# One final sum on GpSimd, weights doubled by one transfer each, residuals batch by batch, two store queues and new orders

## What was changed

The final sum of the third sparse batch (`fin.2`) is done on GpSimd, by six products and two additions. Three weights or biases that stand twice in SBUF (`we`, `b64`, `wm`) are loaded by one transfer each, with a source that is read twice, where there were two; `row_be` is now issued ahead of `wm`. `ar` works on one batch at a time, and its first piece stands ahead of `a2.0`. Of the last sparse and the last dense batch's three stores, the second and third are issued by ScalarE. All five orders are new, and `WARM` has four entries where it had six.

```diff
 PE_ORDER = """
-w.0:0 a1.0:0 w.1:1 a2.0:0 a2.1:1 ar.0:2 ar.1:3 a3.0:2 a3.1:3 a1.1:1 cb.0:0 w.2:4 a2.2:1 a2.3:4 bf.0:0 a1.2:5
...
-D2.19:3 D2.20:0 D1.45:4 D1.46:5 D1.47:1 D2.21:4 D2.22:0 D2.23:1
+w.0:0 a1.0:0 ar.0:1 a2.0:0 a2.1:2 ar.1:3 a3.0:1 a3.1:3 a1.1:2 cb.0:0 a1.2:4 a2.2:2 a2.3:5 ft.0:4 bf.0:0 w.1:6
...
+a4.3:6 a7.0:3 a7.1:2 a5.1:6 w.2:3 hr.0:6 hr.1:0 a6.2:2 a4.4:0 a6.3:6 a3.6:7 a3.7:1 w.3:3 b1.0:5 a4.5:3 b1.1:0
...
+D2.19:4 D1.45:5 D2.20:3 D1.46:4 D1.47:5 D2.21:7 D2.22:3 D2.23:5
...
 DVE_ORDER = """
...
-da.15 da.16 da.17 da.18 fin.0 fin.1 fin.2 da.19 da.20 fin.3 da.21 da.22 da.23 fin.4
...
+da.15 da.16 da.17 fin.0 da.18 fin.1 da.19 fin.3 da.20 fin.4 da.21 da.22 da.23
...
 POOL_ORDER = """
...
-so.23 so.24 so.25 so.26 so.27 so.28 so.29 so.30 so.31 so.32 so.33 so.34 so.35 so.36
+so.23 so.24 so.25 so.26 so.27 so.28 so.29 so.30 so.31 so.32 so.33 so.34 so.35 so.36 fin.2
...
 SP_ORDER = """
...
-lw.29 lx.31 lw.30 lx.32 lx.33 lw.31 lx.34 lw.32 lx.35 lw.33 lx.36 lw.34 lw.35 od.0 lw.36 yl.0 yl.1 yl.2 yl.3
-od.1 yl.4 out.0 out.1 out.2 out.3 od.2 out.4
...
+lx.30 lw.30 lx.31 lx.32 lx.33 lw.31 lw.32 lw.33 lx.34 lw.34 lx.35 lx.36 lw.35 lw.36 yl.0 od.0 yl.1 yl.2 od.1
+yl.3 yl.4 out.0 out.1 out.2 out.3 out.4 od.2
 """
+LAST = [("out", NS - 1), ("od", len(DENSE) - 1)]
...
-WARM = (7, 3, 2, 1, 4, 2)
+WARM = (7, 1, 8, 1)
...
+        def twice(ap):
+
+            return ap.unsqueeze(0).broadcast_to([2, *ap.shape])
+
+        def fin_of(n):
+
+            if ("fin", n) in ON_POOL:
+                return "op", sum(("fin", m) in ON_POOL for m in range(n + 1))
+            return "ob", sum(("fin", m) not in ON_POOL for m in range(n + 1))
...
+        def store(eng, name, n, first, end):
+            if name == "out":
+                wait(eng, *fin_of(n))
+                b = SPARSE[n]
+            else:
+                wait(eng, "da", E * (n + 1))
+                b = DENSE[n]
+            to = out[b, 0:TP - 1, :].rearrange("(p j) d -> p (j d)", j=NJ)
+            parts = [(to[lo:hi], h2[lo:hi, b, :]) for lo, hi in (SPLIT[0], (SPLIT[0][1], P - 1))]
+            parts.append((out[b, TP - 1:TP, :], h2[P - 1:P, b, 0:D]))
+            for dst, src in parts[first:end]:
+                eng.dma_start(dst, src).then_inc(s_out, 16)
...
-            for s in range(2):
-                sp.dma_start(we_d[HALF[s], :], we).then_inc(S["we"], 16)
+            sp.dma_start(we_d[:], twice(we)).then_inc(S["we"], 16)
...
-                        wait(sp, "ob", n - YG + 1)
+                        wait(sp, *fin_of(n - YG))
...
+                    store(sp, name, n, 0, 1 if (name, n) in LAST else 3)
...
+                if name == "fin":
+                    pool.wait_ge(s_yl[n % YG], 32 * (n // YG + 1))
+                    k, b = fin_of(n)[1] - 1, SPARSE[n]
+                    wait(pool, "op", k)
+                    w = w_top[:, b // 2, :, :].rearrange("p s (j b) -> p s j b", b=2)
+                    for s in range(2):
+                        for j in range(NJ):
+                            last = pool.tensor_scalar(prod[:, s, j, :], flat(yg[:, n % YG, s, :])[j],
+                                                      w[:, s, j, b % 2:b % 2 + 1], None, ALU.mult)
+                    last.then_inc(S["prod"], 1)
+                    wait(pool, "prod", 2 * k + 1)
+                    pool.tensor_tensor(prod[:, 0, :, :], prod[:, 0, :, :], prod[:, 1, :, :], ALU.add).then_inc(S["prod"], 1)
+                    wait(pool, "prod", 2 * k + 2)
+                    v = h2[:, b, :].rearrange("p (j d) -> p j d", j=NJ)
+                    pool.tensor_tensor(v, v, prod[:, 0, :, :], ALU.add).then_inc(S["op"], 1)
...
-            for s in range(2):
-                act.dma_start(bias64[HALF[s], 0:4], b64).then_inc(S["b64"], 16)
-            for s in range(2):
-                act.dma_start(wm_d[HALF[s], :, :], wm).then_inc(S["wm"], 16)
+            act.dma_start(bias64[:, 0:4], twice(b64)).then_inc(S["b64"], 16)
+            act.dma_start(row_be[:], b_rows[:, 0:D].broadcast_to([P, D])).then_inc(S["rows"], 16)
+            act.dma_start(wm_d[:], twice(wm))\
+                .then_inc(S["wm"], 16)
             act.wait_ge(S["ident"], 4)
             act.activation(tiny[:], ident[0:1, 0:1], ACT.Silu)
-            act.dma_start(row_be[:], b_rows[:, 0:D].broadcast_to([P, D])).then_inc(S["rows"], 16)
...
+            for name, n in LAST:
+                store(act, name, n, 1, 3)
...
-                if name == "ar" and s == 1:
+                if name == "ar":
 
                     pe.wait_ge(s_xt[b], 16)
-                    if n == 1:
+                    if n == 0:
                         pe.wait_ge(S["rows"], 16)
                         pe.wait_ge(S["init"], 1)
-                    fs = [claim(name, n - 1, nth("n1", n - 1)), claim(name, n, nth("n1", n))]
...
+                    f = claim(name, n, nth("n1", n))
...
```

More of the change, by code:

```diff
@@ L86 @@
-L2.27:1 T.31:0 L1.29:2 D1.32:5 D1.33:6 L2.28:2 T.32:7 L2.29:3 L1.30:1 D1.34:2 L1.31:0 T.33:4 D2.14:1 L2.30:0
-L1.32:5 T.34:4 L1.33:6 T.35:0 L2.31:3 L1.34:4 L2.32:5 D1.35:3 L2.33:0 T.36:5 L2.34:4 L1.35:1 D1.36:5 L1.36:4
-D1.37:1 L2.35:0 L2.36:4 D2.15:3 D1.38:4 D2.16:0 D1.39:3 D2.17:5 D1.40:0 D2.18:4 D1.41:5 D1.42:3 D1.43:0 D1.44:4
-D2.19:3 D2.20:0 D1.45:4 D1.46:5 D1.47:1 D2.21:4 D2.22:0 D2.23:1
+w.0:0 a1.0:0 ar.0:1 a2.0:0 a2.1:2 ar.1:3 a3.0:1 a3.1:3 a1.1:2 cb.0:0 a1.2:4 a2.2:2 a2.3:5 ft.0:4 bf.0:0 w.1:6
@@ new lines @@
+a4.0:1 a3.2:5 a3.3:2 a4.1:3 a2.4:0 a2.5:6 a5.0:3 a1.3:5 a6.0:3 a6.1:2 a3.4:6 a3.5:0 a4.2:4 fn.0:5 a2.6:1 a2.7:7
+a4.3:6 a7.0:3 a7.1:2 a5.1:6 w.2:3 hr.0:6 hr.1:0 a6.2:2 a4.4:0 a6.3:6 a3.6:7 a3.7:1 w.3:3 b1.0:5 a4.5:3 b1.1:0
+bq.0:5 bq.1:0 sc0.0:5 sc1.0:7 sc2.0:2 sc0.1:0 sc1.1:1 sc2.1:5 a7.2:7 pt0.0:2 pt1.0:4 pt2.0:3 a7.3:6 a5.2:0
+at.0:2 a4.6:1 pt0.1:5 hr.2:6 pt1.1:3 pt2.1:0 a6.4:5 hr.3:2 at.1:0 a4.7:1 a6.5:6 b1.2:1 a5.3:3 a7.4:5 bq.2:1
+a6.6:3 sc0.2:1 sc1.2:2 sc2.2:0 b1.3:4 h1.0:7 h1.1:1 bq.3:4 pt0.2:0 pt1.2:2 pt2.2:5 sc0.3:4 sc1.3:0 sc2.3:7
@@ new lines @@
+a7.5:6 g1.0:1 at.2:4 pt0.3:1 pt1.3:7 pt2.3:0 hr.4:6 g2.0:1 at.3:0 hr.5:1 a6.7:6 D1.0:4 h1.2:7 b1.4:0 bq.4:0
+D1.1:1 h1.3:5 rk.0:2 sc0.4:0 g1.1:5 sc1.4:7 b1.5:2 g2.1:5 sc2.4:3 bq.5:0 a7.6:5 D1.2:2 pt0.4:3 sc0.5:0 pt1.4:7
+sc1.5:5 pt2.4:3 rk.1:7 a7.7:3 sc2.5:6 at.4:0 pt0.5:6 pt1.5:7 pt2.5:3 D1.3:5 hr.6:4 at.5:3 ct.0:7 D1.4:4 hr.7:0
+bd.0:7 D2.0:5 h1.4:0 D1.5:3 b1.6:4 h1.5:2 D1.6:3 g1.2:2 D1.7:3 g2.2:2 bq.6:4 D1.8:3 b1.7:2 D1.9:7 sc0.6:4
+sc1.6:0 D2.1:2 rk.2:1 bq.7:6 sc2.6:4 sc0.7:6 cnt.0:1 D2.2:0 D1.10:5 D1.11:3 sc1.7:7 D1.12:5 sc2.7:1 D1.13:2
@@ new lines @@
+pt0.6:4 pt1.6:3 D2.3:0 D1.14:6 pt2.6:3 pt0.7:5 D2.4:1 pt1.7:4 pt2.7:3 at.6:5 D1.15:4 D2.5:6 D2.6:3 at.7:5 h1.6:0
+D1.16:0 D1.17:4 T.0:5 T.1:2 D1.18:1 L1.0:5 T.2:2 L1.1:4 h1.7:0 T.3:7 L2.0:6 T.4:5 T.5:4 L2.1:2 L1.2:0 L1.3:6
+g1.3:2 L2.2:5 T.6:0 L1.4:6 L2.3:1 T.7:2 g2.3:7 T.8:6 L2.4:0 L1.5:5 L1.6:4 D1.19:7 T.9:5 L1.7:2 L2.5:1 L2.6:4
+D1.20:6 T.10:5 L1.8:4 D2.7:1 T.11:2 L2.7:7 L1.9:0 D1.21:5 T.12:6 ct.1:4 L1.10:0 L2.8:3 D1.22:2 L1.11:5 L2.9:0
+bd.1:6 L2.10:7 L1.12:5 T.13:3 T.14:6 T.15:4 D2.8:0 L2.11:3 L2.12:6 T.16:5 L1.13:7 L1.14:3 D1.23:2 D1.24:7
@@ new lines @@
+L1.15:4 D2.9:3 T.17:6 L2.13:1 L2.14:2 L1.16:0 D1.25:1 ct.2:2 L2.15:4 T.18:6 L1.17:7 T.19:1 T.20:0 L1.18:6
+L2.16:4 D1.26:7 T.21:3 L2.17:1 L2.18:6 L1.19:0 D2.10:1 L1.20:0 T.22:3 L2.19:6 T.23:7 L1.21:4 L2.20:0 D1.27:6
+D2.11:7 T.24:0 L1.22:4 L2.21:2 L1.23:3 T.25:0 L2.22:4 D2.12:5 D1.28:3 T.26:0 L2.23:6 L1.24:1 L1.25:3 D2.13:6
+T.27:0 T.28:4 L2.24:1 L1.26:7 D1.29:2 L1.27:1 L2.25:7 D1.30:4 L1.28:5 T.29:0 L2.26:1 D1.31:7 T.30:3 L2.27:1
+D1.32:2 T.31:4 L1.29:1 L2.28:3 L1.30:6 T.32:4 D1.33:1 D1.34:0 T.33:5 L2.29:7 L1.31:4 D2.14:3 T.34:7 L2.30:6
@@ L90 @@
+L1.32:5 L1.33:1 L2.31:6 T.35:4 L2.32:5 L1.34:7 L2.33:1 T.36:6 L1.35:4 D1.35:3 L2.34:7 D1.36:4 L2.35:0 L1.36:3
+bd.2:6 D1.37:5 L2.36:3 D2.15:0 D1.38:7 D2.16:3 D1.39:5 D1.40:0 D1.41:7 D2.17:3 D2.18:5 D1.42:0 D1.43:3 D1.44:7
+D2.19:4 D1.45:5 D2.20:3 D1.46:4 D1.47:5 D2.21:7 D2.22:3 D2.23:5
 """
 DVE_ORDER = """
-a3.0 cb.0 a3.1 l1.0 bf.0 l1.1 a3.2 a3.3 ft.0 a6.0 a6.1 a3.4 l2.1 a3.5 mp.0 l1.4 hv.0 hr.0 fn.0 hr.1 l3.0 a6.2
-l3.1 a3.6 a6.3 sc0.0 bq.1 sc1.0 sc2.0 a3.7 sc0.1 a7.2 be1.0 sc1.1 sc2.1 mp.1 at.0 hv.2 hr.2 at.1 a6.4 l4.1 hr.3
@@ L94 @@
[L94 to L98, removed]
@@ L99 @@
-yv.13 yv.14 da.9 yv.15 da.10 yv.16 xT.19 yv.17 xT.22 yv.18 xT.23 yv.19 da.11 yv.20 yv.21 xT.25 yv.22 yv.23 da.12
-yv.24 xT.28 yv.25 da.13 yv.26 bd.2 yv.27 yv.28 xT.31 xT.32 yv.29 yv.30 yv.31 yv.32 da.14 yv.33 yv.34 yv.35 yv.36
-da.15 da.16 da.17 da.18 fin.0 fin.1 fin.2 da.19 da.20 fin.3 da.21 da.22 da.23 fin.4
+a3.0 cb.0 a3.1 l1.0 l1.1 bf.0 a3.2 a3.3 ft.0 a6.0 a6.1 a3.4 l2.1 a3.5 mp.0 l1.4 fn.0 hr.0 hr.1 a6.2 l3.0 l3.1
+a3.6 a6.3 a3.7 sc0.0 sc1.0 sc2.0 sc0.1 sc1.1 a4.5 a7.2 sc2.1 pt0.0 l1.6 mp.1 at.0 hv.2 hr.2 a6.4 be1.0 l3.2 at.1
@@ new lines @@
+hv.3 hr.3 bq.2 l4.1 l3.3 sc0.2 sc1.2 sc2.2 a6.5 a7.4 a6.6 h1.0 sc0.3 sc1.3 pt2.2 a7.5 sc2.3 mp.2 at.2 g2.0 hr.4
```

(51 more changed lines are left out.)

18 lines of the change are left out of this document (8 added, 10 removed).

## The computation

```python
h = silu(conv1d(xt, w_compress, b_compress))          # 128 -> 64 channels
h = silu(conv1d(h, w_main, b_main, padding=1))        # 64 -> 64, three taps
h = conv1d(h, w_expand, b_expand)                     # 64 -> 128
y = layer_norm(h.T + x, g_conv_norm, b_conv_norm)
ff = gelu(y @ w_ff1.T + b_ff1) @ w_ff2.T + b_ff2
h = max_over_3_tokens(layer_norm(ff + y, g_ff_norm, b_ff_norm))   # 373 tokens
n = layernorm(h)
h = h + softmax((n @ Wq + bq) * 128 ** -0.5 @ (n @ Wk + bk).T) @ n
n = layernorm(h)
gate = softmax(relu(n @ gw1 + gb1) @ gw2 + gb2)       # 8 experts
top_w, top_idx = top_k(gate, 2); top_w = softmax(top_w)
out = h + sum over the two experts e of top_w[e] * (gelu(n @ we1[e] + be1[e]) @ we2[e] + be2[e])
```

## Baseline

| what | us |
|---|---|
| time, median of 3 runs (239.74 to 245.91) | 242.55 |
| the profiled execution's own time | 241.82 |
| its span in the profile | 240.0 |
| TensorE busy (92% of the span) | 220.1 |
| VectorE busy (64%) | 153.8 |
| ScalarE busy (58%) | 140.2 |
| GpSimd busy (50%) | 121.1 |

### One profiled run, no edit

How to read it: one execution, slowest core, us unless ns; L and a number is a source line. 1 busy time by engine, 2 the same in 40 slices (tenths; PEclk the granted TensorE clock), 3 DMA queues, 4 the chain that set the end, 5 groups by cost and what they waited for, 6 DMA issues and landing times.

```text
span 240.0 us, 5497 instructions
## 1 busy us (share of the span) xinstructions
PE 220.1 (92%) x1605; PEld 176.3 (73%) x1605; DVE 153.8 (64%) x674; ACT 140.2 (58%) x313; POOL 121.1 (50%) x194
## 2 busy tenths in 40 slices
...
GB/s 134 252 247 313 391 401 406 256 0 4 32 0 3 33 43 45 47 30 100 36 38 45 47 93 147 113 270 166 120 275 226 219 250 149 250 96 38 205 211 96
...
## 3 DMA queue, kind: packets, MB, share of 16 engines
...
HBM read 10.23 MB, written 14.34 MB: 102 GB/s over the span
## 4 chain that ended last, share of the span: by engine, by line
PE 49%; DVE 17%; issue 10%; SPq 9%; DMA 7%; ACT 4%; POOL 1%; ACTq 1%; DVEq 0%; POOLq 0%
PE PS L1210 6%; PE PS L1217 5%; PE PS L1127 4%; PE PS L1145 4%; PE PS L1242 4%; SPq L446 4%; PE PS L1233 3%; PE PS L993 3%; PE PS L1134 3%; SPq L457 3%; DMA ys<-yblk,blk_x 3%; DVE stat L701 2%; SPq L448 2%; DMA wm_d<-in_wm 2%; DVE x_sb L935 2%
## 5 line engine op out<-in xcount | busy, mean ns | idle before, releaser
L560 POOL DMA_INDIRECT ys<-yblk,blk_x x37 | 36.0, 973 | 39.3 <-DVE yblk L962 26.7
L555 POOL DMA_INDIRECT xs<-rows_x,pos_x x30 | 36.2, 1208 | 10.1 <-issue 9.2
L1210 PE MATMUL PS<-xt_sb,w_all 128*128 128x373 f32 x96 | 36.9, 484 | 0.8 <-ACT xt_sb L653 0.7
L1217 PEld LDWEIGHTS PS<-w_all,gd 128*125 128x125 f32 x288 | 34.7, 190 | 3.5 <-issue 1.0
L1217 PE MATMUL PS<-w_all,gd 128*125 128x128 f32 x288 | 35.9, 276 | 0.4 <-DVE x_sb L935 0.2
L673 ACT ACTIVATE gd<-PS,bias 128x373 f32<-128x373 f32 x48 | 26.5, 574 | 13.8 <-PE PS L1210 7.4
L684 ACT ACTIVATE gb_t<-PS,blk_w 128x128 f32<-128x128 f32 x58 | 18.0, 366 | 20.7 <-PE PS L1242 8.4
L529 POOL TENSOR_TENSOR rstd<-ve,mhalf 125x3 f32<-125x3 f32 x32 | 27.6, 864 | 2.5
L935 DVE SCALAR_TENSOR_TENSOR x_sb<-PS,comb,x_sb 125x128 f32<-125x128 f32 x72 | 20.7, 342 | 9.9 <-PE PS L1217 7.6
L526 POOL TENSOR_TENSOR ve<-mv,eps 125x3 f32<-125x3 f32 x32 | 6.4, 201 | 36.9 <-DVE mv L705 36.7
L962 DVE TENSOR_TENSOR yblk<-PS,blk_w 128x128 f32<-128x128 f32 x29 | 8.2, 287 | 25.2 <-PE PS L1242 21.7
...
## 6 DMA issues: line engine op xcount, KB each, us to landing
...
```

Source lines behind the costliest of these rows:

```text
L555: pool.indirect_dma_start(xs, bass.IndirectOffsetOnAxis(ap=pos_x[:, b // 2, s, i:i + 1], axis=0), rows_x[:, k, s, j, :], None).then_inc(s_ ...
L560: pool.indirect_dma_start(ys, bass.IndirectOffsetOnAxis(ap=blk_x[n % SLOTS][:, t, D:XW].bitcast(u32), axis=0), yblk[n % YBUF][:, t, :], No ...
L1210: pe.matmul(f[:, 0:TP], w_all[:, k % E, c * 128:(c + 1) * 128], x32[:, DENSE[k // E], 0:TP], start=True, stop=True).then_inc(S["D1"], 1)
L1217: last = pe.matmul(f[0:P, j * D:(j + 1) * D], gd[:, n % GD, c, OFF[j]:OFF[j] + P], w_all[:, n % E, H + c * D:H + (c + 1) * D], start=(c == ...
```

## Measured

Run time went up by 5.4%.

The changed kernel takes 254.13 us (median of 10 runs, 252.04 to 257.25) where the kernel before took 241.85 us beside it (10 runs). The ratio is 1.054, 95% interval 1.0486 to 1.0595: 5.4% slower. Ratios leave disturbed executions out, so they can differ a little from the ratio of two medians. The profiled executions span 252.8 and 240.0 us.

What follows compares the result with a forecast made beforehand. TensorE was taken to bound the kernel from 8 to 234.3 us, the weights' transfer before that. Gains 1.5 + 1.75 + 0.3 = 3.5 us, less 0.5 us in the middle, from 242.55 us made 239.5 us, range 236.3 to 243.0.

Steps and rivals of the forecast that it cites:

- one issue fewer ahead of the main convolution's weights: Start, ScalarE's queue: one issue fewer ahead of the weights' transfer, an estimated 0.6 us gained.
- The residual ahead of the convolution: Start: the first batch's residual, 0.88 + 1.22 us on TensorE, fills part of the weights' wait; 1.5 us with the issue.
- the whole forecast gain of 3.5 us: Whole kernel: 1.5 us at the start plus 1.75 and 0.3 us at the end, before 0.5 us lost in the middle.
- the 1.75 us of a sum go once: End: after TensorE's last product, one batch's sum on VectorE saves its 1.75 us once, not twice.
- TensorE ends where it did: End: TensorE's last product comes no earlier or later than before, so only the 5.7 us after it shrink.
- two store queues give 0.3 us: End: the last store's issues, 0.75 us and one more, run on two queues, an estimated 0.3 us gained.
- The first and the last part: End: one sum's 1.75 us saved once after TensorE's last product, and 0.3 us from issuing the last store on two queues.
- the two terms: End: the 1.75 us of one sum and the 0.3 us of two store queues, taken off the 5.7 us after TensorE.
- The part between: End: the claim that TensorE still ends where it did before the change.
- The middle, 60 to 214 us, counted at 0.5 us lost: Middle: TensorE has no less work, new orders cost or give a microsecond or so; 0.5 us lost.
- The rival that the prediction named: Middle: new orders open TensorE waits or its clock falls, some 5 us more than gained, 244 us and more; slower by over 2%: 0.06.
- its other half, a falling clock: Middle: TensorE's clock falls in one of the opened waits; shares the rival's 5 us, no chance of its own.

## Looking back

### Why the prediction was wrong

The forecast was 239.5 us, 1.2% faster than 242.55; measured are 254.13 against 241.85 us, 5.4% slower.

**The main cause: the doubled transfers.** The prediction counted on one issue fewer ahead of the main convolution's weights, 0.6 us, and put the transfer itself at no more than before. That step failed. Loading the 96 KB of these weights by one transfer, whose source has an outermost dimension of 2, makes them land some 8 us later: the convolution starts at 15.68 us instead of 7.41. With two transfers each again, and all else as changed, the kernel takes 1.015 of the time before (1.003 to 1.027) instead of 1.054. With the doubled transfers alone, put into the kernel before, it takes 1.054 (1.042 to 1.066), and TensorE waits 9.48 us for the weights. The shape is enough to make them late without any row read twice: two transfers of 48 KB that read every row once, but as 2 times 32 rows, made TensorE wait 4.18 us where it was 0.60, and the kernel took 1.030 (1.012 to 1.047). What adds the rest of the 9.48 us, the one large transfer, the rows read twice or the other two doubled transfers, no run shows. While the slow transfer ran, ScalarE's queue used 5.8% of the 16 DMA engines, 0.93 of one engine, with SyncE's loads on all of them beside it.

The Trainium skill, page "DMA: Bandwidth & Descriptors", section "Rules for kernel authors", states the rule: the number of engines is set by the slowest dimension of the access patterns, and an outermost dimension of fewer than 16, for example a leading broadcast of c copies, confines the whole transfer to at most c engines. The trace agrees as far as it goes: 0.93 of one engine, and packets that trickle until 15 us; which engines they were, no run here shows.

The issue was not one fewer either. The bias has one in place of two, but `row_be` now stands ahead of the weights: they were issued at 2.32 us, where their first half was issued at 2.02 us before, and with two transfers each behind `row_be` at 2.87 us.

**How the lateness grew.** The convolution is 8.3 us late. The last convolution of the first two batches is only 7.3 us late (20.94 in place of 13.66 us), since one batch's residual was already done during the wait. At the sixteenth of GpSimd's 32 norm factors it is 10.2 us, at the last row scatter 12.25 us. With two transfers each in the new orders the sixteenth norm factor was 3.1 us late, with the change's start but the old orders 1.6 us. So most of the 10.2 us is the transfers', and what is not wait is in part pace: the 24 products of the first main convolution took 2.20 us and 1.21 us in the kernel before. Why the pace differs, the runs don't settle (below).

**The residual ahead of the convolution, counted with the issue at 1.5 us gained.** It does fill the wait. But the room for it on TensorE was 1.54 us, 0.94 us of warming products that it replaces and 0.60 us of idle time, and it takes 2.1 us in its old place and 2.2 to 3.3 us in its new one. With two transfers each the convolution started at 9.22 us in the new orders and at 9.56 us in the old ones, instead of 7.41 us; in the old orders the last convolution began at 14.83 us instead of 13.66, 1.2 us later. That the sign was wrong is not shown by this, since the products of that run were slower from 4.97 us on, ahead of everything that was moved. That the gain did not come is: all of the change but the doubled transfers and the new orders took 1.0035 of the time before (0.995 to 1.012), where the whole forecast gain of 3.5 us would be 0.986.

**The end: the 1.75 us of a sum go once, TensorE ends where it did, and two store queues give 0.3 us.** The first and the last part held nearly in the run without doubled transfers and with the old orders: after TensorE's last product 4.1 us follow, not 5.7, where the two terms would make it 3.65. The part between failed: TensorE's last product came 18.0 us after the last scatter's start, not 16.35, because a sum that waits 1.80 us for its load now stood ahead of a dense accumulation, and TensorE waited 1.60 us for the bank that this accumulation frees. From the last scatter to the end it was 22.1 us as before (22.05), so nothing was gained. GpSimd's 6.3 us for the sum were not free either: half a sum on VectorE beside its additions took 1.70 us there, 2.08 us in the changed kernel, instead of 0.87.

**The middle, 60 to 214 us, counted at 0.5 us lost.** TensorE was idle there for 13.4 us instead of 7.6, in waits of about 1 us each. With doubled transfers undone it was 14.4 us in the new orders and 8.3 us in the old ones, so it is the orders. By the times of these two kernels, 1.015 and 1.0035 of the kernel before, that is about one point, but their intervals overlap, so its price in time stays open. Which of the moved pieces costs it wasn't tried. The rival that the prediction named, waits that open in the middle, was real, though the transfers are the larger part of the loss; its other half, a falling clock, was not: the granted clock reads 1.00 from 60 to 214 us.
